# Expert numbers by one compare-and-multiply per candidate over both tiles

### What does this kernel compute?

```python
sub_scores = jnp.einsum('nhcf,hcef->nhce', qh, keys)
s, idx = jax.lax.top_k(sub_scores, K)                       # two halves, 8 of 128 each
all_scores = (s[:, :, 0, :, None] + s[:, :, 1, None, :]).reshape(-1, H, K * K)
all_idx = (idx[:, :, 0, :, None] * E + idx[:, :, 1, None, :]).reshape(-1, H, K * K)
best_s, best_pos = jax.lax.top_k(all_scores, K)
indices = jnp.take_along_axis(all_idx, best_pos, axis=-1)   # the expert numbers
w_down = w_down_embed[indices]
w_up = w_up_embed[indices]
```

### What does the change do?

For both tiles at once, 20 `scalar_tensor_tensor` instructions (one for each candidate c) compute (best == c) * pair_i[c] over 128 numbers each, in place of one comparison over 20 x 64 elements in bf16 and one multiplication over 20 x 64 elements for each tile. There is no drain between the 20, and one behind them. `mark()` stands where `mark(0)` stood, ahead of the sum of tile 0; `mark(1)` in `tail` goes. `sum_numbers(t)` reads a tile's half of `choice`, in which one candidate lies 128 f32 behind the other and no longer 64. The constant tile `cand` goes.

```diff
-        choice = masked_flat[:, 0:ROWS * CAND].rearrange("p (c n) -> p c n", c=CAND)
-        is_choice = masked_flat[:, ROWS * CAND:ROWS * CAND * 3 // 2].bitcast(BF16).rearrange("p (c n) -> p c n", c=CAND)
+        choice = masked_flat[:, 0:TILES * ROWS * CAND].rearrange("p (c n) -> p c n", c=CAND)
...
-            def mark(t):
-
-                n = slice(HEADS * t, HEADS * (t + 1))
-                step(dve.tensor_tensor(is_choice, best_bf[:, ROWS * t:ROWS * (t + 1)].unsqueeze(1).to_broadcast([P, CAND, ROWS]),
-                                       cand[:, :, :], ALU.is_equal))
-                step(dve.tensor_tensor(choice.rearrange("p c (n k) -> p c n k", k=TOPK), is_choice.rearrange("p c (n k) -> p c n k", k=TOPK),
-                                       pair_i[:, n, :].rearrange("p n c -> p c n").unsqueeze(3).to_broadcast([P, CAND, HEADS, TOPK]), ALU.mult))
-
-            def sum_numbers():
-                step(dve.tensor_reduce(expert[:, :], choice.rearrange("p c n -> p n c"), AX_X, ALU.add))
+            def mark():
+
+                best = best_bf[:, :].rearrange("p (n k) -> p n k", k=TOPK)
+                for c in range(CAND):
+                    dve.scalar_tensor_tensor(choice[:, c, :].rearrange("p (n k) -> p n k", k=TOPK), best, float(c),
+                                             pair_i[:, :, c:c + 1].to_broadcast([P, TILES * HEADS, TOPK]), ALU.is_equal, ALU.mult)
+                dve.drain()
+
+            def sum_numbers(t):
+                step(dve.tensor_reduce(expert[:, :], choice[:, :, ROWS * t:ROWS * (t + 1)].rearrange("p c n -> p n c"), AX_X, ALU.add))
...
                     choose(it + 1)
-                    mark(0)
-                    sum_numbers()
+                    mark()
+                    sum_numbers(0)
                     hand_over_numbers(0)
...
                 if next_one:
-                    mark(1)
                     gate_sums(it + 1)
...
                 if next_one:
-                    sum_numbers()
+                    sum_numbers(1)
```

More of the change, by code:

```diff
@@ L136, in build @@
         bq3 = sb("bq3", [P, HEADS, 3])
-        cand = sb("cand", [P, CAND, ROWS], BF16)
         prio = sb("prio", [P, ROTS], BF16)
@@ L857, in _ @@
             dve.memset(ones_bf[:, :], 1.0)
-            dve.tensor_copy(cand[:, :, :], cst[:, C_CAND:C_CAND + CAND].unsqueeze(2).to_broadcast([P, CAND, ROWS]))
             dve.tensor_copy(bq3[:, :, :], vec[:, BQ:BQ + HEADS].unsqueeze(2).to_broadcast([P, HEADS, 3]))
```

### What did one profiled run look like?

How to read it: one execution, slowest core, us unless ns; L and a number is a source line. 1 busy time by engine, 2 the same in 40 slices (tenths; PEclk the granted TensorE clock), 3 DMA queues, 4 the chain that set the end, 5 groups by cost and what they waited for, 6 DMA issues and landing times.

```text
span 10942.2 us, 119040 instructions
## 1 busy us (share of the span) xinstructions
PE 6671.8 (61%) x20046; PEld 3859.1 (35%) x20046; DVE 8329.3 (76%) x41188; ACT 3855.3 (35%) x10954; POOL 8067.1 (74%) x8329
## 2 busy tenths in 40 slices
PE   4566666665666666666666666666666666666663
PEld 3333333333333333333333333333333333333331
DVE  6777787787777777877877778778777777787784
ACT  1333333333333333333333333333333333333332
POOL 2777777777777777777777777777777777777777
PEclk7777777777777777777777777777777777777776
DMA  1333333333333333333333333333333333333333
GB/s 39 102 103 102 103 101 102 103 101 102 102 102 102 102 102 103 101 102 103 102 102 103 102 103 101 102 103 101 102 102 102 102 102 102 103 102 102 102 102 98
DMA packets 419437, 1098.56 MB, mean 100 GB/s; under 512 B 136161, under 2 KB 154210, under 8 KB 418914
## 3 DMA queue, kind: packets, MB, share of 16 engines
q0 software_dynamic: 397888, 1084.76, 34.7%
q1 hardware_dynamic: 21026, 9.45, 0.3%
HBM read 1085.28 MB, written 8.39 MB: 100 GB/s over the span
## 4 chain that ended last, share of the span: by engine, by line
POOL 46%; DVE 22%; issue 18%; PE 9%; DMA 2%; DVEq 2%; ACT 1%; POOLq 0%; SPq 0%; ACTq 0%; PEldq 0%
POOL ring L383 45%; DVE half_i L1069 5%; DVE half_s L1064 3%; PE ps_mix L596 3%; DVE ring L1140 2%; DMA ring<-table,x_index 2%; DVE best_p L1095 1%; DVE expert L1108 1%; POOL emb_rows L370 1%; PE ps_wide L477 1%; DVE masked_v L1104 1%; DVEq L833 1%; PE ps_wide L444 1%; DVE best_s L1089 1%; PE ps_pair L571 1%
## 5 line engine op out<-in xcount | busy, mean ns | idle before, releaser
L383 POOL DMA_INDIRECT ring<-table,x_index x8192 | 7939.0, 969 | 2722.0 <-issue 2462.5
L596 PE MATMUL ps_mix<-ring,cst 128*128 128x512 f32 x4096 | 2425.4, 751 | 801.4 <-ACT ring L751 801.4
L1140 DVE SCALAR_TENSOR_TENSOR ring<-ring,x_expert 128x128 f32<-128x128 f32 x8192 | 1838.2, 287 | 1149.0 <-DMA ring<-table,x_index 1144.3
L751 ACT ACTIVATE ring<-ring,value 128x128 f32<-128x128 f32 x8192 | 2452.7, 388 | 559.2 <-DVE value L1147 559.2
L596 PEld LDWEIGHTS ps_mix<-ring,cst 128*128 128x128 f32 x4096 | 983.9, 249 | 2039.2 <-issue 1151.6
L438 PE MATMUL ps_tr<-cst,xhat 128*128 128x128 f32 x512 | 155.3, 400 | 1430.8 <-DVE xhat L905 1430.8
L518 PE MATMUL ps_wide<-masked_v,weights 128*128 128x272 f32 x4096 | 1006.3, 400 | 27.6 <-DVE picked L1012 23.6
L518 PEld LDWEIGHTS ps_wide<-masked_v,weights 128*128 128x128 f32 x4096 | 760.8, 191 | 288.3 <-DVE picked L1012 117.9
L1140 DVE DVE_READ_ACCUMULATOR ring<-ring,x_expert 128x1 f32 x8192 | 668.2, 82 | 0.0
L438 PEld LDWEIGHTS ps_tr<-cst,xhat 128*128 128x128 f32 x512 | 70.7, 186 | 1560.8 <-DVE xhat L905 1537.2
L1016 DVE TENSOR_REDUCE hashed<-picked 128x136 f32<-128x544 f32 x512 | 548.1, 1071 | 46.7
(11 more groups left out here) (208 smaller groups left out, 10719.8 us busy)
## 6 DMA issues: line engine op xcount, KB each, us to landing
ring<-table,x_index POOLq DMA_INDIRECT x8192, 2.9
out<-out_rows SPq DMA_DIRECT2D x128, 64.0 KB
emb_rows<-emb,ids_now POOLq DMA_INDIRECT x128, 3.4
w_sb<-w POOLq DMA_DIRECT2D x2, 512.0 KB, 6.2
ring<-wq POOLq DMA_DIRECT2D x1, 512.0 KB, 8.3
ring<-keysT POOLq DMA_DIRECT2D x1, 512.0 KB, 9.0
ring<-wblk SPq DMA_DIRECT2D x1, 256.0 KB
cst<-consts SPq DMA_DIRECT2D x1, 174.5 KB
```

The costliest lines, as they stand in the source:

```text
L383: pool.indirect_dma_start(out=ring[:, g % RING, s, :, :].rearrange("p a d -> p (a d)"), out_offset=None, in_=table, in_offset=bass.Indirec ...
L596: mm = pe.matmul(ps_mix[:, :, :], ident, ring[:, g % RING, 4 * n:4 * n + 4, 1, :], start=(first and n == 0), stop=(g % (GROUPS // TILES) = ...
L751: ins = act.activation(ring[:, g % RING, s, 1, :], ring[:, g % RING, s, 1, :], ACT.Copy, scale=value[:, g % RING, s:s + 1])
L1140: ins = dve.scalar_tensor_tensor(row, row, 1.0, x_expert[:, t, :], ALU.mult, ALU.mult, accum_out=dot[:, g % 2, s:s + 1])
```

### What were the times without the change?

| what | value |
|---|---|
| time, median of 3 runs (lowest to highest) | 10931.88 us (10925.62 to 10944.32) |
| the profiled execution: its span | 10942.2 us |
| VectorE (DVE) busy | 8329.3 us, 76% |
| GpSimd (POOL) busy | 8067.1 us, 74% |
| TensorE (PE) busy | 6671.8 us, 61% |
| chain that ended last, by engine | POOL 46%, DVE 22%, issue 18%, PE 9% |
| one scalar_tensor_tensor of 128x128 f32 (L1140) | 287 ns busy, mean of 8192 |

### What did the forecast say?

The prediction took a loop through VectorE and GpSimd, joined by tile 0's hand-over, as the bound. To 10931.88 us it added 1.8 us for each of 64 sequences, 115 us, and nothing for savings: 11047 us, 11015 to 11090 in 8 of 10.

### Faster or slower?

Run time stayed within half a per cent, up by 0.34%.

The kernel after takes 10975.93 us (median of 5 runs, 10951.58 to 10993.17) against 10931.88 us; the ratio is 1.0034, with a 95% interval of 1.0022 to 1.0046. It is slower by 37 us by the ratio (44 us by the two medians), about a third of the 115 us that were forecast. The profiled executions span 10974.1 us after and 10942.2 us before.

The account below looks back on a forecast made before the run.

Parts of the forecast that it names:

- the 115 us that were forecast: Between `choose` and the hand-over of tile 0: 1.8 us more for each sequence, 64 times, counted in full.
- The size of the new stretch: From `choose` to tile 0's sum: 19 x 0.205 + 0.29 + 0.08 for the drain = 4.27 us, before 2.47.
- the things that could have saved time: Strongest way to no loss, in marking and sum: both together 10915 us; faster by over 0.2% had chance 0.04.
- bf16 input: In the 20 marking instructions: reading bf16 lets one advance in 0.14 us, so the stretch takes 3.0 us.
- the sum kept its 2.29 us: Tile 0's sum, estimated unchanged at 2.29 us; the way to no loss had about 1.5 us through the wider stride.
- Saved are one marking in `tail` (2.4 us of VectorE) and two drains, all off the path, so I count nothing for them.: Behind tile 0's hand-over: 2.4 us of VectorE and two drains saved, claimed to change the time by nothing.

### Why was the prediction right in its sign and wrong in its size?

**The main cause: the marking of both tiles now stands between `choose` and the hand-over of tile 0's numbers, and this costs 1.74 us for each sequence, 111 us in 64.** GpSimd waits for that hand-over in every sequence, before and after, so the stretch counts in full. With the old two instructions for each tile moved to the same place the kernel took 11020.52 us, 45 us more than the kernel after: it is the place that costs, and the new form is the cheaper one.

**The size of the new stretch was right.** The forecast was 4.27 us in place of 2.47, from the pace at which 128-element instructions follow each other without a drain (0.205 us), not from the 0.29 us that one alone is busy. It took 4.20 us. Neither of the things that could have saved time came: bf16 input did not quicken the pace (0.21 us), and the sum kept its 2.29 us with its numbers twice as far apart.

**The step that failed: "Saved are one marking in `tail` (2.4 us of VectorE) and two drains, all off the path, so I count nothing for them."** The marking of tile 1 was off VectorE's path, but it ran while GpSimd issued the gathers that pace the loop, and it held two of these up in every sequence: 1.50 and 1.26 us on average in place of 0.95. Taking it out of the tail gives 0.88 us back for each sequence, 0.88 x 63 = 55 us. This is shown from both sides: in each of four kernels without that marking in the tail, the first 16 gathers take 20.0 to 20.1 us, in each of three with it 21.0 us; put back alone into the tail of the kernel after, it lengthened them from 20.10 to 21.00 us; a sum of 2.36 us with one input, put at the same place, leaves the first 16 gathers at 20.1 us. It is not VectorE's time that counts there but what it reads: two inputs in SBUF. Of 507 gathers that began under long instructions with one input in SBUF and one in PSUM, none was stretched by more than 0.012 us.

The Trainium skill states such a rule: "SBUF — State Buffer", section "Who interferes with whom", says that a VectorE instruction with two inputs in SBUF contends with a GpSimd instruction that reads SBUF, and that a tensor_reduce never does on this chip. The traces agree: 1.51 us under the comparison, 0.95 us under the sum. The same section tells of a probe in which tensor_copy stalled a DMA and tensor_tensor did not; the indirect DMAs here, which GpSimd issues and whose row numbers lie in SBUF, are stalled by tensor_tensor.

**A second term that was not foreseen: TensorE's clock, 0.45 us for each sequence, 0.45 x 63 = 28 us.** Late in the tower TensorE waits some 10 us for `kv_diag`, a product on VectorE; behind it, at a granted clock of 0.50 (1.2 GHz), it mixes one group of gathered rows before it transposes the activations `z` that the choice of experts needs. On average the 8 matmuls of the mixing took 5.07 us at a mean granted clock of 0.64 in their first 4 us before, and 4.62 us at 0.75 after; where they end later than `z`, they hold up the loop. With half of these matmuls left out, the stretch from `kv_diag` to the first top-8 took 9.61 us in the one kernel and 9.57 in the other, in place of 10.59 and 10.15, so that the clock made the whole of this difference. Why the higher level was granted sooner in the kernel after was not tried; it may be no more than where the rise fell in the iteration.

**What cannot be forecast so: the rest.** 111 - 55 - 28 = 28 us, and the trace's other stages add 0.07 us for each sequence, 4 us: that is the 32 us between the two profiled spans; the runs differ by 37 by the ratio. Such sums did not hold in the experiments. Leaving the marking out of the old kernel's tail gave 21 us and not 55, though the first gathers were quicker by the full amount, for gathers 16 to 95 then took 0.92 us more: the whole of VectorE's work had moved against the gathers, and other instructions with two inputs in SBUF, the multiplication `hashed_n` above all, ran into more of them. Over the eight kernels measured these 80 gathers took 102.6 to 103.6 us, and the stretch behind `kv_diag` 10.1 to 11.1 us in the six that mix in full. What a shift does to these two was not foreseen in any run, and some 60 us hang on each. That before and after happen to have nearly the same 80 gathers (102.64 and 102.73 us) is an accident of this pair.

The range of 11015 to 11090 us was too narrow on its lower side: 10976 us is the forecast less the tail's 55 us, less 16 more.

### What carries over to other kernels?

Work that is off the path of its own engine can still be on the path of another that it holds up: before such work is counted as free, look at the durations of the other engine's instructions while it runs, and whether they are longer than the usual one. A loop between two engines is lengthened in full by all that is put between the last result and the hand-over, so what only the second tile needs belongs behind the hand-over of the first, even at the price of what it holds up there: the old marking of tile 1 cost 2.46 us for each sequence ahead of the hand-over and 0.88 us behind it. Whether the new instructions, with tile 1's half left behind the hand-over, do better than either kernel was not tried. Where many gathers and many VectorE instructions share an interval, forecast the total with a spread of the collisions that a shift can add or take away, and judge an experiment by the stage that it touches before its total.

### What did the runs show of the hardware?

A gather that begins while a VectorE instruction with two inputs in SBUF runs is held by it, and ends 0.81 to 0.82 us after it does, whether that instruction takes 0.4 or 1.5 us. In the kernel before, 452 gathers began at least 0.04 us behind the start, and 0.15 us ahead of the end, of such an instruction of over 0.4 us, and 442 of them ended so; of the 146 that began within its first 0.04 us none was held. In the sequence shown, the comparison ended at 5237.42 + 0.82 = 5238.24 and its gather at 5239.06; this gather met the multiplication as well, which began at 5238.32, and was not held by it. The multiplication ended at 5239.81 and the next gather at 5240.63.

The train of 20 is less regular. It ran from 5917.40 to 5921.52, and the gather that it held ended at 5922.35, but the gather before, begun within the train as well, took 0.98 us. This was so in 48 of the 63 sequences in which gathers met the train; in the other 15 two or three gathers ran within it at 0.94 to 0.95 us each, none was held, and the train took 4.17 to 4.25 us in place of 4.12 to 4.13. What decides between the two was not tried.

The 8192 dot products have two inputs in SBUF too, but each is busy for only 0.29 us and has an accumulator read behind it. In the kernel before they held 395 gathers, by 0.07 us on average and by 0.16 us at most.
